# Reordering GpSimd's start, moving theta's squares to ScalarE, and the first weight tile ahead of the lower y in a four-layer graph kernel

## What was changed

The small constants are set before the identity's memset; the first two adjacency loads wait for the first chunk of in2 in place of the second, and stand ahead of the affine_select. The squares of theta and wt, and the scaling of theta, move from GpSimd (between loads 13 and 14) to ScalarE, behind `y_high(4)`. TensorE's `theta_norms` moves from step 13 to step 18 and VectorE's `norm_steps` from step 24 to step 27. The lower y of the first four tiles, until now ahead of VectorE's first weight tile, are made two at a time behind weight tiles 0 and 1, and the next four behind 2 and 3.

```diff
--- before.py
+++ after.py
@@ -186,7 +186,7 @@
         out_stored = [sem("out_stored0"), sem("out_stored1")]
         const_ready = sem("const_ready")
         ones_ready = sem("ones_ready")
-        pool_step = sem("pool_step")
+        theta_weighed = sem("theta_weighed")
         bias_ready = sem("bias_ready")
         pool_reduced = sem("pool_reduced")
         dve_step = sem("dve_step")
@@ -394,13 +394,10 @@
         @block.gpsimd
         def _(pool):
             nc.gpsimd.memset(ones[:, :], 1.0).then_inc(ones_ready, 1)
-            nc.gpsimd.memset(ident[:, :], 0.0).then_inc(const_ready, 1)
-            pool.wait_ge(const_ready, 1)
-            nc.gpsimd.affine_select(out=ident[:, :], in_=ident[:, :], compare_op=ALU.not_equal, fill=1.0,
-                                    base=0, pattern=[[-1, P]], channel_multiplier=1).then_inc(const_ready, 1)
             nc.gpsimd.memset(R_BIAS, float(np.log(SCALE_W))).then_inc(bias_ready, 1)
             nc.gpsimd.memset(R_BIAS_CUT, float(np.log(SCALE_W * HIGH_CUT))).then_inc(bias_ready, 1)
             nc.gpsimd.memset(E_BIAS, float(np.log(SCALE_Y))).then_inc(bias_ready, 1)
+            nc.gpsimd.memset(ident[:, :], 0.0).then_inc(const_ready, 1)
             nc.gpsimd.memset(eps_col[:, :], EPS).then_inc(const_ready, 1)
             nc.gpsimd.memset(alone_row, ALONE_ROW).then_inc(const_ready, 1)
             nc.gpsimd.memset(x_alone[:, D:DX], T * ALONE).then_inc(const_ready, 1)
@@ -428,9 +425,12 @@
                 pool.dma_start(xr, x_nodes[:, c * SPAN_TILES:(c + 1) * SPAN_TILES, :], accum_op=ALU.add)\
                     .then_inc(residual_in, 16)
 
-            pool.wait_ge(in2_in[1], 16)
+            pool.wait_ge(in2_in[0], 16)
             load_adj(0)
             load_adj(1)
+            pool.wait_ge(const_ready, 6)
+            nc.gpsimd.affine_select(out=ident[:, :], in_=ident[:, :], compare_op=ALU.not_equal, fill=1.0,
+                                    base=0, pattern=[[-1, P]], channel_multiplier=1).then_inc(const_ready, 1)
             pool.wait_ge(x_in[0], 16)
             load_adj(2)
             load_adj(3)
@@ -440,22 +440,9 @@
                 load_adj(3 + 2 * k)
             add_x(SPANS - 1)
 
-            def theta_squares():
-
-                pool.wait_ge(weights_in[3], 16)
-                pool.wait_ge(weights_in[4], 16)
-                nc.gpsimd.tensor_tensor(squares[:, 0:D], wt_sb[:, :], wt_sb[:, :], ALU.mult).then_inc(squares_ready, 1)
-                for k in range(ORDERS):
-                    last = nc.gpsimd.tensor_scalar(th[:, k * D:(k + 1) * D], th[:, k * D:(k + 1) * D], COEFF[k], 1.0,
-                                                   ALU.mult, ALU.mult)
-                last.then_inc(pool_step, 1)
-                pool.wait_ge(pool_step, 1)
-                nc.gpsimd.tensor_tensor(squares[:, D:], th[:, :], th[:, :], ALU.mult).then_inc(squares_ready, 1)
-
             pool.wait_ge(f_row_done, QUADS)
             for load in range(10, LOADS):
                 if load == 14:
-                    theta_squares()
                     pool.wait_ge(y_ready, T)
                 load_adj(load)
                 if load in RESIDUAL_AT:
@@ -527,6 +514,17 @@
                 chunk = slice(c * SPAN, (c + 1) * SPAN)
                 act.wait_ge(u_low_ready, 2 * (c + 1))
                 nc.scalar.copy(u_words[0:1, chunk], u_words[32:33, chunk]).then_inc(u_fixed, 1)
+
+            def theta_squares():
+
+                act.wait_ge(weights_in[3], 16)
+                act.wait_ge(weights_in[4], 16)
+                nc.scalar.activation(squares[:, 0:D], wt_sb[:, :], ACT.Square).then_inc(squares_ready, 1)
+                for k in range(ORDERS):
+                    last = nc.scalar.mul(th[:, k * D:(k + 1) * D], th[:, k * D:(k + 1) * D], COEFF[k])
+                last.then_inc(theta_weighed, 1)
+                act.wait_ge(theta_weighed, 1)
+                nc.scalar.activation(squares[:, D:], th[:, :], ACT.Square).then_inc(squares_ready, 1)
 
             f_row(0)
             u_exp(0)
@@ -550,6 +548,7 @@
             f_row(7)
             e_and_r(4)
             y_high(4)
+            theta_squares()
             u_exp(4)
             u_exp(5)
             u_exp(6)
@@ -842,14 +841,12 @@
             nc.vector.tensor_copy(u_words[0:1, 0:SPAN], u_words[32:33, 0:SPAN]).then_inc(u_fixed, 1)
             f_cols(1)
             r_low(0)
-            for t in range(QUAD):
-                y_low(t)
 
             SUM_X_AT = 25
             U_AT = {6: 2, 8: 3, 14: 4, 15: 5, 18: 6, 20: 7}
             COLS_AT = {0: 2, 1: 3, 3: 4, 5: 5, 8: 6, 10: 7}
             R_AT = {1: 1, 4: 2, 8: 3, 12: 4}
-            Y_AT = {1: 4, 2: 6, 4: 8, 5: 10, 6: 12, 7: 14, 9: 16, 10: 18, 11: 20, 12: 22, 13: 24, 14: 26, 15: 28, 16: 30}
+            Y_AT = {0: 0, 1: 2, 2: 4, 3: 6, 4: 8, 5: 10, 6: 12, 7: 14, 9: 16, 10: 18, 11: 20, 12: 22, 13: 24, 14: 26, 15: 28, 16: 30}
             JOIN_AT, SHIFT_AT = 5, {1: 28, 2: 28, 3: 24}
             for c in range(SPANS):
                 for j in range(T):
@@ -866,7 +863,7 @@
                         u_low(U_AT[n])
                     if n == 22:
                         limits_steps()
-                    if n == 24:
+                    if n == 27:
                         norm_steps()
                     if n == SUM_X_AT:
                         sum_x()
@@ -1245,7 +1242,7 @@
                         turn_f(TURN_AFTER[j])
                     if c == 0 and j in ROW_AFTER:
                         f_row(ROW_AFTER[j])
-                    if c == 0 and j == 13:
+                    if c == 0 and j == 18:
                         theta_norms()
                 if c == 0:
                     pe.wait_ge(y_ready, T)
```

## The computation

```python
# 1: attention; f1, f2 are one number per node
in_fts = inlayer2 @ W1.T
logits = adj * ((in_fts @ w2 + b2)[:, None] + (in_fts @ w3 + b3)[None, :])
coefs = softmax(leaky_relu(logits, 0.01) - 1e9 * (1 - (adj > 0)), axis=1)
x = layernorm(x + coefs @ x)
# 2: diffusion with the row sums of A' (a*adj, its diagonal lifted by 1-a), W and b
x = layernorm(x + relu((inv_deg[:, None] * A_prime @ x) @ W.T + b))
# 3: Chebyshev, K = 5: T0 = x, T1 = adj @ x, Tk = 2 adj @ T(k-1) - T(k-2)
x = layernorm(x + einsum('kni,kio,k->no', T_stack, theta, coeff))
# 4:
x = layernorm(x + adj @ x)
```

## The kernel as it stood

| what | value |
| --- | --- |
| median of 3 runs | 968.72 us (967.45 to 969.87) |
| profiled execution: its time, its span | 968.5 us, 966.7 us |
| TensorE busy | 936.3 us, 97% |
| VectorE busy | 432.5 us, 45% |
| ScalarE busy | 147.3 us, 15% |
| GpSimd busy | 59.2 us, 6% |
| granted TensorE clock, mean | 0.988 |

### Its profile

One profiled execution on the slowest core, in us unless ns is written; L12 is line 12 of the kernel. 1 busy time (PEld: TensorE's weight loads), 2 busy tenths in 40 slices (PEclk: granted clock), 3 DMA queues, 4 the chain that ended last, 5 costly groups with the idle time before them and its releaser, 6 DMA issues.

```text
span 966.7 us, 21831 instructions
## 1 busy us (share of the span) xinstructions
PE 936.3 (97%) x9818; PEld 849.4 (88%) x9818; DVE 432.5 (45%) x996; ACT 147.3 (15%) x409; POOL 59.2 (6%) x95
## 2 busy tenths in 40 slices
PE   7979999997999999999999999999999999999997
PEld 4869999996888888999999999999999999988886
DVE  2979999993456465111112212212123353343233
ACT  4623222242411111000000000000000010000000
POOL 2261432100000000000000000000000000000000
PEclk9979999997999999999999999999999999999999
DMA  9999999930000000000000000000000000000000
GB/s 307 146 116 106 99 106 116 110 57 3 2 1 2 1 1 1 1 1 1 1 1 1 1 2 1 1 1 1 1 1 1 2 1 1 1 12 13 22 23 23
DMA packets 24753, 31.21 MB, mean 32 GB/s; under 512 B 1504, under 2 KB 22496, under 8 KB 24160
## 3 DMA queue, kind: packets, MB, share of 16 engines
q0 software_dynamic: 18416, 20.45, 20.4%
q1 hardware_dynamic: 5968, 9.44, 2.7%
q10 hardware_dynamic: 288, 0.13, 0.1%
HBM read 78.25 MB, written 2.10 MB: 83 GB/s over the span
## 4 chain that ended last, share of the span: by engine, by line
PE 92%; DMA 3%; issue 2%; POOL 2%; DVE 1%; ACT 0%; DVEq 0%; POOLq 0%
PE bank L1381 58%; PE bank L1327 12%; PE bank L1215 6%; PE bank L1213 5%; PE bank L1216 5%; PE bank L1391 3%; DMA work<-x_nodes 3%; PE bank L1290 1%; PE bank L1304 1%; PE bank L1321 1%; POOL adj L414 1%; POOL th L449 0%; PE bank L1259 0%; PE bank L1199 0%; POOL work L421 0%
## 5 line engine op out<-in xcount | busy, mean ns | idle before, releaser
L1381 PE MATMUL bank<-work,adj 128*128 128x256 f16 x5120 | 580.5, 273 | 0.0
L1381 PEld LDWEIGHTS bank<-work,adj 128*128 128x128 fp8e4 x5120 | 501.2, 98 | 56.8 <-DVE work L1071 0.3
L1124 DVE SCALAR_TENSOR_TENSOR h<-bank,scales,h 128x256 f32<-128x256 f32 x64 | 31.0, 484 | 340.3 <-ACT h L665 340.3
L1213 PE MATMUL bank<-xh,work 128*128 (+1 forms) x1024 | 179.2, 220 | 3.8 <-DVE work L697 3.7
L1215 PE MATMUL bank<-xh,work 128*128 (+1 forms) x1024 | 179.1, 224 | 0.0
L1216 PE MATMUL bank<-xh,work 128*128 (+1 forms) x1024 | 179.0, 219 | 0.0
L697 DVE SCALAR_TENSOR_TENSOR work<-h,r_words,adj 128x1024 f32<-128x1024 f32 x128 | 163.9, 1292 | 17.1 <-PE bank L1216 12.4
L1327 PE MATMUL bank<-work,adj 128*128 128x257 f16 x1024 | 118.3, 274 | 0.6 <-DVE work L988 0.6
L1327 PEld LDWEIGHTS bank<-work,adj 128*128 128x128 fp8e4 x1024 | 100.2, 98 | 15.2 <-DVE work L988 0.9
L1213 PEld LDWEIGHTS bank<-xh,work 128*128 128x128 f16 x1024 | 99.7, 97 | 6.1 <-issue 5.9
L1216 PEld LDWEIGHTS bank<-xh,work 128*128 128x128 f16 x1024 | 102.4, 100 | 0.0
(11 more groups left out here) (159 smaller groups left out, 430.3 us busy)
## 6 DMA issues: line engine op xcount, KB each, us to landing
adj<-adj_blocks POOLq DMA_DIRECT2D x64, 256.0 KB, 18.0
adj<-in_t SPq DMA_DIRECT2D x4, 1024.0 KB, 8.7
adj<-x_nodes SPq DMA_DIRECT2D x4, 512.0 KB, 12.8
work<-x_nodes POOLq DMA_DIRECT2D x4, 512.0 KB, 7.6
out<-h SPq DMA_DIRECT2D x7, 256.0 KB, 2.2
tmp<-x_nodes POOLq DMA_DIRECT2D x3, 512.0 KB, 10.0
tmp<-x_nodes SPq DMA_DIRECT2D x1, 512.0 KB, 3.6
th<-theta SPq DMA_DIRECT2D x1, 320.0 KB, 19.8
```

Source lines behind the costliest of these rows:

```text
L1124: last = stt(new_b3[:, 2 * pair:2 * pair + 2, :], sums(n)[pair][:, :, 0, :], scale, low_sums(n, pair), ALU.mult, ALU.add)
L1213: mm(att_acc(c, t), top, y_top, start=(first and t % PER_BANK == 0), stop=False, skip_group_check=True)
L1381: last = mm(sums(n)[u // 2][:, u % 2, :, :].rearrange("p q d -> p (q d)"), adj3[:, j, t * P:(t + 1) * P], src[:, j, :, :].rearrange("p q d ...
```

## Forecast, written ahead of the run

VectorE was taken to bound the attention until about step 28, then TensorE. Minus 6.2 us plus 4 to 7 us came near nothing, likeliest minus 1: 967.5 us, range 961.0 to 971.5.

## On the chip

The kernel needs nearly the same time, 0.17% more.

The changed kernel takes 970.04 us (median of 11 runs, 967.64 to 971.66) against 968.16 us (966.96 to 970.05, 11 runs) for the kernel before. The ratio is 1.0017, 95% interval 1.0010 to 1.0025: slower by a little under 2 us, less than 0.3%. The profiled execution has a span of 968.2 us against 966.7 us, 1.5 us more; the interval is 1.0 to 2.4 us.

What follows compares the result with a forecast made beforehand.

Steps and rivals of the forecast that it cites:

- The gain by the squares: In the attention, ending TensorE's 7.0 us wait for GpSimd's squares saves VectorE's idle time and slowed tiles, together 6.2 us.
- The set-up that starts with the instruction: At GpSimd's start, set-up begins when the affine_select is reached; behind the loads the identity is ready at 18.5, not 11.5.
- The other case: At GpSimd's start, the set-up runs by itself, identity still at 11.5; gain 6 to 7 us, 962 us; no chance given.
- The delay of VectorE's columns: Before the weight tiles, the late identity delays TensorE's first weight matmul and pushes VectorE's columns back by 4 to 7 us.
- the halved clock: At TensorE's start, if the longer pause halves the clock for a while, the first weight matmul starts near 30, not 27.5.
- ScalarE's squares don't delay the upper u: In the attention, ScalarE has room for the squares; delaying the upper u, with late identity and halved clock, meant 972 us.
- The early loads bring nothing: At the first weight tile, earlier loads save up to its 3.13 us wait, but this is hidden behind the identity.

## Review

### Why the prediction came out on the wrong side of no change

The cause of the outcome: GpSimd's first affine_select has some 10 us of idle time ahead of it that begin when GpSimd reaches it. Putting two adjacency loads ahead of it, which wait for data until 7.1 us, moved the identity from 11.49 to 20.24 us and TensorE's first weight matmul from 22.97 to 30.26 us. With only the affine_select put back ahead of the loads the kernel took 963.7 us instead of 970.0.

- **The gain by the squares.** VectorE makes the weight tiles, and it stood idle when TensorE waited for GpSimd's squares. This was predicted to be worth 6.2 us (4.67 us of VectorE's idle time and 1.5 us of slowed tiles): right. With only the squares on ScalarE, TensorE's sums of them behind step 18 and the norm steps behind step 27, the kernel went from 968.2 to 962.0 us. How much of it the later sums would have brought with the squares left on GpSimd, no run shows: TensorE takes them at 59.34 us there, and GpSimd had the squares ready at 56.87 in the kernel before.
- **The set-up that starts with the instruction**, read from two gaps of 10.13 and 9.38 us in the trace before: right, though the second gap was no measure of the first. It was 6.2 to 6.3 us in four of the eight profiles and 9.0 to 10.0 in the others. With a scratch affine_select first, the gap stood ahead of that one (10.90 us) and the identity's had none. The other case, a set-up that runs by itself from the start (962 us), did not occur. The Trainium skill (GPSIMD Engine Reference, 2.1 Instruction dispatch) says that the first call to a freshly loaded kernel pays for loading its code, about 6 us, with no instruction in the profile. The trace agrees on the form and differs on the size: 9.6 to 11.3 us in eight profiles, and the measurement decides.
- **The delay of VectorE's columns**, predicted as 4 to 7 us and then used in the sum as about 5: this is the step that failed, "Sum: minus 6.2 plus 4 to 7, near nothing; likeliest minus 1". It measured 7.3 us (the columns of the seventh group of four source tiles at 46.22 us for 38.94). The first weight matmul was forecast near 27.5 us and came at 30.26. Two terms were too small. The identity was forecast for 18.5 us and came at 20.24, because the gap was 11.25 us instead of 10.13 and the two loads were issued by 8.71 us instead of 8.1. And the halved clock was put in as an "if": TensorE stood idle for 9.66 us, longer than the 7.0 us that had brought its clock from 1.00 to 0.63 in the stretch from 50 to 60 us of the kernel before. The same trace held the answer. In the changed kernel the clock fell to 0.57 from 12 to 23 us, and the next row f took 3.40 us instead of 1.98. With dummy matmuls in the pause the clock stayed at 1.00 and the first weight matmul came 1.63 us earlier.
- **The whole sum with measured terms**: 7.3 - 6.2 is +1.1 us at tile 18. One of VectorE's small steps between the tiles took 0.43 us instead of 0.18, which makes it +1.3 at tile 28, ready at 83.24 us for 81.93. In the changed kernel TensorE took that tile up at once, at 83.39; in the kernel before only at 82.53, being still at work. So 0.86 us were left there, and the attention ended 0.96 us later. The other half microsecond of the span came behind it, where an unexplained pause was 2.83 us for 2.29. The 1.9 us between the medians are 0.4 more than the two profiled executions differ by, and that stays open.
- **ScalarE's squares don't delay the upper u**: right. They took from 53.36 to 55.4 us, and VectorE's next part of u, the lower half at 57.78, did not wait for them.
- **The early loads bring nothing**: right in the changed kernel, where the first weight tile had its data and still stood 3.6 us later than before.
- **The order of the lower y** got no term in the sum. It is free only while something else delays the first tile: with an early identity the attention ended 1.16 us later with the new order than with the old one, although the times (963.7 and 962.9 us) don't settle that.
- **The parts overlap.** The prediction added them, rightly in this case, since both are counted in VectorE's time. But they can't be priced one by one from the kernel before: the new start of GpSimd alone delays the columns by 7.9 us and costs only 4.0 us, since the late TensorE then no longer waits for the squares. On top of the moved squares, the new start and the new order of y cost 8.1 us (970.0 against 962.0).

### What to carry to other kernels

Before an engine's instructions are reordered, look in the trace for idle time that nothing released: if it comes ahead of the first use of some operation, it moves with that operation, and what is put ahead of it is added to it. Such an operation belongs first in the program, or a small one of its kind does (with one of 128x8 first, the changed order took 964.2 us instead of 970.0). When a forecast opens a pause on TensorE that is longer than one behind which the trace already shows a low clock, the low clock is part of the sum, not a special case. Here 4.58 us were enough: with the small affine_select first, the row f behind that pause took 3.37 us instead of 1.98.

### What was not expected of the hardware

- A pause without a releaser stood in the middle of four transposes after the attention in seven of the eight profiles (2.28 to 2.83 us); with 28 more matmuls in TensorE's program it was gone, and with it some 3 us of the span. Why it stands there, and why the longer program removes it, no run here shows. Whoever tries dummy matmuls has to look for such shifts before putting a gain down to the clock.
- GpSimd's idle time ahead of its first affine_select varied between 9.61 and 11.25 us in the eight profiles. Ahead of its later partition_all_reduce there was idle time without a releaser in all eight as well, so the first operation of one kind doesn't pay for the other. It was 8.95 to 9.97 us in the four slowest kernels (9.38 before, 9.52 after) and 6.21 to 6.33 us in the four fastest, where GpSimd reached it some 4 to 10 us earlier. What makes the difference stays open.
- TensorE's clock fell in the first 12 us to a mean of 0.86 in two profiles, where it had waited 1.87 and 2.09 us for in2, and stayed at 1.00 in those with 0.71 to 1.26 us: the eight matmuls behind took 5.37 us instead of 3.67. The length of the pause alone doesn't settle it: later in the start, behind the wait for the identity, the next row f took 3.35 us after a pause of 1.59 us (the kernel with the early identity and the old order of y), but 1.98 us after 1.96 us (the same with the new order) and after 2.35 us (the kernel before). The Trainium skill (TensorE: Matmul & The Clock Gate, Part 1: The HAM clock gate) says that the clock is throttled by default and that activity releases it; the trace agrees, with 0.57 behind a pause of 9.66 us and 1.00 with the pause filled.
